# A graph kernel's last edge loop: VectorE's messages and additions ahead of the next group's products

## The diff under test

In VectorE's turn, the products of group k+2 move from ahead of the messages of k+1 to behind the additions of k. What is computed, the buffers and the waits of each step are the same; nothing changes on the other engines. Ahead of the loop the order is as before.

```diff
@@ -1433,11 +1433,11 @@
             word = next_word(eng, i, u)
             if is_group(k + 3):
                 node_one_hots(k + 3, (u + 3) % U, i + 1 + (u + 3) // U)
-            if is_group(k + 2):
-                products(k + 2, (u + 2) % U, i + 1 + (u + 2) // U)
             if is_group(k + 1):
                 messages(k + 1, (u + 1) % U)
             add(k, word)
+            if is_group(k + 2):
+                products(k + 2, (u + 2) % U, i + 1 + (u + 2) // U)
             if u < U - 1 and is_unit(i - 1) and u + 1 < x.tiles(i - 1):
                 x.add_bias(eng, i - 1, None, (q + 3) % NE, (q + 1) % 2, u + 1)
             if u == U - 1 and is_unit(i):
```

## The program it belongs to

```python
h = (x_flat @ W_gat).reshape(M, HEADS, NUM_EXPERTS)
e = leaky_relu(a_src[src] + a_dst[dst], 0.2)
ee = exp(e - segment_max(e, dst)[dst])
alpha = ee / (segment_sum(ee, dst)[dst] + 1e-16)
agg = segment_sum(h[src] * alpha[:, :, None], dst) + b_gat
scores = layernorm(agg).reshape(M, HEADS, NUM_EXPERTS).mean(1)   # top 2, softmax
for ei in range(NUM_EXPERTS):
    hh = gelu(x @ W1[ei] + b1[ei])                               # 256 -> 512
    out = out + g[..., None] * (hh @ W2[ei] + b2[ei])            # 512 -> 256
```

## Where the time went without the edit

| | before |
|---|---|
| time, median of 3 runs | 4108.65 us (4101.4 to 4114.51) |
| profiled execution, time / span | 4112.5 us / 4110.7 us |
| granted TensorE clock, mean | 0.904 |
| busy: PE / PEld / DVE / ACT / POOL | 83% / 64% / 72% / 18% / 52% |
| gathers of the fused loop (L1372) | 848, mean 945 ns, idle before them 439.3 us |
| `terms` (L1481), `sums` (L1491) on PE | 12 and 8 matmuls a group |
| one-hots of a group (L1415, DVE) | 0.69 us |
| additions of a group (L1429, DVE) | four of 176 ns mean |

### One profiled run, no edit

One profiled execution on the slowest core, in us unless ns is written; L12 is line 12 of the kernel. 1 busy time (PEld: TensorE's weight loads), 2 busy tenths in 40 slices (PEclk: granted clock), 3 DMA queues, 4 the chain that ended last, 5 costly groups with the idle time before them and its releaser, 6 DMA issues. The chain is left out here.

```text
span 4110.7 us, 82686 instructions
## 1 busy us (share of the span) xinstructions
PE 3403.7 (83%) x20840; PEld 2619.6 (64%) x20841; DVE 2951.5 (72%) x6957; ACT 756.4 (18%) x2250; POOL 2145.5 (52%) x2264
## 2 busy tenths in 40 slices
PE   3988766728888888888888888875699999999985
PEld 2766555616666666666666666655476777777774
DVE  8988887867888878778888888866454445454547
ACT  5433311201111111111111111106111111111103
POOL 0000000026777777777777777750477777777770
PEclk7988878859999999999999999995799999999967
DMA  3111021137777777777777777781233333333328
GB/s 118 59 35 39 34 67 52 41 72 204 214 215 216 216 212 216 212 213 217 216 216 215 217 216 215 215 154 47 48 66 64 64 64 65 63 65 65 64 49 313
DMA packets 344116, 550.18 MB, mean 134 GB/s; under 512 B 73304, under 2 KB 243247, under 8 KB 343840
## 3 DMA queue, kind: packets, MB, share of 16 engines
q1 hardware_dynamic: 220994, 310.36, 25.3%
q0 software_dynamic: 94192, 208.34, 21.5%
q10 hardware_dynamic: 28782, 29.85, 2.6%
HBM read 492.68 MB, written 55.65 MB: 133 GB/s over the span
## 5 line engine op out<-in xcount | busy, mean ns | idle before, releaser
L1586 POOL DMA_INDIRECT slots<-gnn_table,slots x1391 | 1331.8, 957 | 566.9 <-issue 383.2
L1372 POOL DMA_INDIRECT slots<-ffn_table,slots x848 | 801.6, 945 | 439.3 <-issue 244.6
L1748 PE MATMUL bank<-slots 128*128 128x260 f32 x3424 | 903.4, 409 | 1.4 <-DVE slots L1681 1.4
L1748 PEld LDWEIGHTS bank<-slots 128*128 128x128 f32 x3424 | 647.4, 199 | 89.3 <-DVE slots L1681 1.9
L1730 PE MATMUL four_banks<-terms,slots 128*128 x5136 | 343.3, 170 | 282.4 <-DVE slots L1681 231.9
L1730 PEld LDWEIGHTS four_banks<-terms,slots 128*128 128x128 bf16 x5136 | 270.5, 97 | 474.7 <-issue 403.3
L1681 DVE TENSOR_TENSOR slots<-slots,four_banks 128x1040 f32<-128x1040 f32 x428 | 529.3, 1237 | 14.6
L1742 PE MATMUL four_banks<-weights 128*128 128x272 f32 x1926 | 504.6, 399 | 3.1 <-ACT slots L1638 2.0
L1689 DVE TENSOR_TENSOR acc<-acc,bank 128x260 f32 x856 | 361.8, 423 | 141.1 <-DVE acc L1689 100.5
L1742 PEld LDWEIGHTS four_banks<-weights 128*128 128x128 f32 x1926 | 373.4, 194 | 77.8 <-ACT slots L1638 3.1
L1649 DVE TENSOR_TENSOR slots<-four_banks,weights 128x512 f32<-128x512 f32 x428 | 294.4, 688 | 177.9 <-issue 177.9
(11 more groups left out here) (358 smaller groups left out, 4105.6 us busy)
## 6 DMA issues: line engine op xcount, KB each, us to landing
weights<-gnn_table SPq DMA_DIRECT2D x321, 408.0 KB, 3.6
slots<-gnn_lanes SPq DMA_DIRECT2D x428, 128.0 KB
slots<-ffn_lanes SPq DMA_DIRECT2D x212, 128.0 KB
expert_rows<-slots SPq DMA_DIRECT2D x48, 512.0 KB
slots<-gnn_table,slots POOLq DMA_INDIRECT x1391
wide<-expert_rows SPq DMA_DIRECT2D x8, 2048.0 KB, 14.3
slots<-ffn_table,slots POOLq DMA_INDIRECT x848
weights<-gnn_offsets SPq DMA_DIRECT2D x107, 96.0 KB, 3.7
```

The costliest lines, as they stand in the source:

```text
L1372: eng.indirect_dma_start(out=rows[u][:, t, :], out_offset=None, in_=m.table[g], in_offset=bass.IndirectOffsetOnAxis(ap=slot_index[u][:, t: ...
L1586: eng.indirect_dma_start(out=rows[u][:, t, :], out_offset=None, in_=m.table[g], in_offset=bass.IndirectOffsetOnAxis(ap=slot_index[u][:, t: ...
L1748: last = nc.tensor.matmul(ps_sum[u % 2][t // g.tp], one_hot[u][:, t, :], rows[u][:, t, 0:g.acc], start=t % g.tp == 0, stop=t % g.tp == g.t ...
```

## Expected

The prediction took GpSimd's gathers as the fused loop's bound; 10.5 us back in the loop and about 3 us at its end, 13.5 us off 4108.65 us, gave about 4095 us, range 4081 to 4109 us.

## Timing with the edit

The kernel now needs 0.5% less time.

The changed kernel took 4082.77 us, median of 6 runs (4078.02 to 4092.29), beside 4101.38 us for the kernel before (6 runs, 4095.24 to 4114.51): ratio 0.995, 95% interval 0.9931 to 0.9969. The profiled execution after took 4092.29 us, span 4090.5 us; before it was 4112.5 and 4110.7 us.

The account below looks back on a forecast made before the run.

Parts of the forecast that it names:

- What bounds the loop: Fused loop: GpSimd's 848 gathers bind, issuing alone needs 1067.6 of 1089.1 us; other engines return only GpSimd's waits.
- The wait for the gather: VectorE's products of k+2: late gathers hold up messages and additions, 72 times, 143 us; gathers must land one group sooner.
- The wait for the terms: VectorE's products, waiting for TensorE's terms: no gain of its own forecast; TensorE only gets about one period more slack.
- how much of GpSimd's loss comes back: GpSimd's waits for sums of four groups earlier: 21 us lost beyond usual gaps, of which 10.5 us come back.
- The stalls at the one-hots: VectorE's one-hots of k+3, ahead of both orders: stalls stay, longest 6.1 us, and keep half of the 21 us.
- The end of the loop: After the last gather lands: one set of messages and four additions no longer precede its own messages, about 3 us saved.
- The way to the other side: Loop: later messages, TensorE more often at half pace, GpSimd waits 21 us more: about 4130 us; slower: chance 0.08.

Follow-up runs that it names:

- the second comparison: The changed kernel run once more, unedited, beside the kernel before on another kernel's chip: 4080.31 us beside 4096.56 us, ratio 0.9954.

## Looking back

### Why the prediction was right in kind and too small

The main cause of the gain: GpSimd, which issues 848 gathers at about 1.25 us each and bounds this loop, lost less time waiting for buffers to come free (a gather's buffer is free when TensorE has made the sums of four groups earlier), because VectorE's messages of group k+1 and additions of k no longer stood behind the products of k+2 and their two waits, for a late gather and for TensorE's terms. The gathers' span fell from 1088.2 to 1067.3 us, and to 1068.7 us when the kernel was run again. With the two waits put back ahead of the messages, and the products left in their new place, it was 1090.0 us.

- **What bounds the loop.** The prediction had the gathers as the bound, and only GpSimd's waits as what can be given back. This held: the median gather is 944 ns in both kernels, and of the 20.9 us by which the span fell, 20.6 us are idle time between gathers over the usual 0.30 us (29.6 us before, 9.0 us after).
- **The wait for the gather.** The prediction had messages and additions held up by products that wait for a late gather, so that the gather must land a group early. This held as far as it went. With the gather's wait put back alone, the span rose by 11.9 us to 1079.2 us; taken away while the terms' wait stayed, it gave 1090.0 - 1073.2 = 16.8 us. A wait of 4.88 us for a gather after the change left no gap over 0.31 us between gathers, where 3.31 us before had cost one of 1.35 us.
- **The wait for the terms, which the prediction put at nothing.** With it put back alone, the span was 1073.2 us, 4.5 to 5.9 us above the two runs of the change; taken away while the gather's wait stayed, it gave 1090.0 - 1079.2 = 10.8 us. Two executions of the same kernel differed by 1.4 us, so this part is above what was seen to vary, but it rests on single traces. Why it costs GpSimd time, when TensorE itself makes the terms, no run takes apart.
- **The step that failed: how much of GpSimd's loss comes back.** The prediction took 21 us as what GpSimd loses to late sums, left half of it to VectorE's stalls at the one-hots of k+3, which come first in its turn in both orders, and had 10.5 us come back in the loop; 20.9 us did. The 21 us were about right: the waits ahead of a group's first gather were 22.5 us before. The half that was to stay was wrong, since only 6.1 us of them stayed (7.9 us when the kernel was run again). With the terms' wait put back and the gather's wait away, which is the change as the prediction saw it, 11.2 us stayed, just the half that was forecast; taking the terms' wait away too gave the other 5.1 us (3.3 us by the second run). And 4.2 us more came from a place that the prediction did not have: the pauses ahead of a group's second gather, where GpSimd's program waits for nothing, were 7.1 us before and 2.9 us after. Why they got shorter is open.
- **The stalls at the one-hots.** They did stay: ten of over 1.2 us in each of the two traces, 39.0 us before and 37.4 us after, each at VectorE's first turn when the loop's body of 16 groups starts over. But they cost GpSimd less. Its waits that follow such a stall within 16 us add up to 14.8 us before, 11.2 us with the terms' wait put back, and 6.1 us after (7.9 us when run again); all its other waits were 7.6 us before and none in those three. This sorting goes by nearness in time and is no proof for a single gap. The likely reading is that a stall eats slack, and there is more of it once VectorE runs further ahead; no run varies the stalls themselves.
- **The end of the loop.** 3 us were forecast; the last products to the last addition took 3.1 us less. With the gather's wait put back this gain was nearly gone (13.8 us from last gather to last addition, 14.0 us before, 10.8 us after).
- **The way to the other side.** Later messages for the next group, and GpSimd waiting twice as long, did not come about: the waits ahead of a group's first gather went down, from 22.5 to 6.1 us. TensorE still falls to half pace, by a lower granted clock, about as often (11 and 10 sets of four expert matmuls between 2960 and 3980 us took over 2.2 us in place of 1.96 us), but not at the same places. Before, 8 of the 11 began 4 to 5 us after VectorE had waited 3.2 to 5.5 us for a gather at its products, and 3 after a stall at the one-hots; after, it was 1 and 8 of 10 (2 and 9 of 11 when run again). So the falls behind late gathers all but went, and others behind the stalls took their place. A small new cost is there: the experts' additions stand behind the products and so behind a late gather, and TensorE waited 3.8 us in all, in 3 times, for them.

Together 13.5 us were forecast to go; the medians differ by 18.6 us, and by 16.3 us in the second comparison (4096.56 to 4080.31 us).

Half of the move would have been worth little or worse. With only the messages ahead, the span was 1075.6 us (0.9964). With only the additions ahead, the kernel took 4345.16 us, 5.6% more, since TensorE's sums, the additions, the messages and TensorE's next terms then make one chain, 6.00 us a turn where GpSimd needs 5.0 us.

### What to carry to other kernels

In an engine's program order, put what waits for the latest and least certain event (a gather's landing) behind all that needs nothing of it, and check each neighbour: here messages first gained, and additions without messages closed a chain through another engine. Count how many buffers of a ring are really in use: one wait in front of an older group's work means that a buffer must be filled a group earlier, with no instruction or byte changed. Count every wait that moves with the instruction, not only the longest: here the lesser one was worth 5.9 us. Do not take what a stall costs now as what it will cost after the change. And look where a long gap stands: one ahead of an instruction for which the program has no wait is not a wait for another engine.

### What the runs showed of the hardware

An in-order VectorE is what makes the wait contagious: with one added wait and no other edit, the messages and additions behind it start later and the gathers' span grows by 11.9 us. The Trainium skill, PSUM — Partial Sum Buffer, "Engine vs sequencer instructions", says that the queues of ScalarE, VectorE and GpSimd are strictly first in, first out. The traces agree.

TensorE's terms get slow before anything counts as a wait for them. In the kernel with only the additions ahead, the messages ended at 3507.48 us, half a microsecond before the terms began at 3507.98 us, and the 12 matmuls took 1.63 us in place of the usual 0.45 us, at a granted clock of 1.00 (3503 to 3514 us), so this is not the half pace. Between 2960 and 3980 us, 51 of 200 sets of terms took over 0.6 us before and 30 of 205 after. What happens inside these sets was not looked into.

GpSimd's pause of up to 1.75 us over the usual gap, ahead of the 114th gather of the loop and every 104th after it, is the same in place in all eight traces. In the kernel with only the additions ahead it stood at all eight places, 13.9 us in all; after the change at two, and at two when that kernel was run again.
